# Attention of a four-phase tower on one core: masking after the exponential, spread norm work and transfers, and shared maximum tiles

## The chip, the cores and the metric

The kernel runs on 1 core of one Trainium2 chip (trn2). The metric is the device time of one execution in microseconds (us); lower is better. The program is one launch of four phases that follow one another: a token mixer (names tok_), a Mamba block (mb_), attention (at_) and a mixture of experts (mo_). The change lies in the attention alone.

## What is computed

The reference runs the four blocks on 8 images of 3137 tokens (padded to 3200 in scratch) with 64 features. The part that matters here is the attention: layer norm and RMS norm of the input, queries in 4 heads and keys and values in 2 (each shared by two query heads) of 16 features, rotary embedding, and then, for each head,

```
scores = q @ k.T * 16 ** -0.5            # 3200 x 3200 per head
scores = where(key > query, -inf, scores)  # causal
out    = softmax(scores) @ v
x2     = x + out @ wo.T
```

Only the blocks on and below the diagonal are computed. Queries and keys are split into bfloat16 parts which are stacked on 96 rows, so that one bfloat16 matmul gives a score at nearly float32 precision.

## The kernel before, in words

`attn_phase` (L1057) works image by image (8 images, pairs in a hardware loop of three rounds, and the last two images behind it). The 3200 tokens are 25 blocks of 128, and 7 stages j of 512 queries each (the last has 128). The transposed scores of stage j are made step by step: for j < 6 a step e is one block of 128 keys (k) and one kv head, 8(j+1) steps in all; for j = 6 it is three or four blocks of keys. That makes 8, 16, 24, 32, 40, 48 and 16 steps, 184 per image (`steps_of`, L1080; SOFF holds the first step of each stage: 0, 8, 24, 48, 80, 120, 168). In what follows "step s" counts within an image.

In a step TensorE writes the scores of two heads to two banks of PSUM (`transposed`, L1482, matmuls of L1500, with a ring of 3 banks ST), ScalarE takes the exponential of each into E (`exponential`, L1659, line L1666, a ring of 4), and TensorE multiplies with V in every second step, for the pair of steps before (`times_v`, L1506, line L1519). The last 8 steps of a stage j < 6, and the last 2 of stage 6, cross the diagonal: there only the columns from the diagonal on are computed (512, 384, 256, 128 wide), and a second matmul (L1503, identity times `mask_k`) adds -1e30 where the key lies after the query.

The exponential needs the maximum of each query over its keys, found beforehand: maximum tiles (`tile`, L1470 on TensorE, L1783 on VectorE) are scores of 128 queries by up to 512 keys, in a ring of 3 banks MX. VectorE reduces each (L1793), and one reduce per 128 queries (L1796) joins them. TILES lists them: for each block i of queries, each head h, the chunks c of 512 keys, 364 per image; the diagonal chunk gets a mask by L1479. `share` (L1124) deals them to the steps: LEAD = 96 are ahead when an image begins, and up to step EVEN = 112 they go at (336 - 96) / 112 = 2.14 a step, from there on at 124 / 72 = 1.72 a step, which includes the next image's first 96. At the end of a stage the maxima are transposed (`turn_max`, L1463), split in two by ScalarE (L1657) and VectorE (L1801) and carried by two transfers of SyncE's queue into rows 96 and 97 of QS (L1348, L1349). The first score of the next stage waits for them (L1487).

Beside that, each image prepares the next. The order is written out by step number, the same on every engine:
- norms: VectorE sums at steps 2 and 12 (`moment`, L1755), GpSimd works at steps 2 and 12 (`norms`, L1963, with two power operations L1978 and L1987 and four wide products), ScalarE squares at step 10.
- transposes at TR0 = 32, projections with rotary embedding of 7 groups at QK0 = 44, 48, 59, 63, 67, 76, 80 (Q at s, its rotated partner at s + 2, splits on GpSimd at s + 3, s + 5, s + 7), values at V0 = 91.
- stacking: SyncE's queue waits for the splits of four (then seven) groups and issues 36 transfers (`stack`, L1338, L1305 and L1310), at QK0[3] + 8 = 71 and QK0[6] + 8 = 88.

The end of a stage j - 1 is worked off in stage j: sums at e = 4 (L1527), reciprocals at e = 4 to 7 (L1807, VectorE), `divide` at e = 8 on GpSimd (L2007), `out_proj` at e = PROJ_AT = 9 on TensorE (L1529, line L1533), the residual and the store behind it. The prologue (L1588) computes the first image's preparation and its LEAD tiles.

GpSimd's program for an image, in the order in which its queue runs it:

```
                            if j > 0 and e == PROJ_AT - 1:
                                divide(Task(where, b, f"DEN{j - 1}"), b * NJ + (j - 1))
                            if not last:
                                for n, at in ((0, 0), (1, 10)):
                                    if s == LN0 + at:
                                        norms(b + 1, 1 - par, n)
```

## Time and profile before

| what | value |
|---|---|
| median of 3 runs | 7196.84 us (7195.9 to 7203.32) |
| profiled execution, its own time | 7193.1 us |
| its span | 7191.3 us |
| busy in the span: TensorE (PE) | 6393.3 us, 89% |
| weight loads (PEld) | 2893.1 us, 40% |
| VectorE (DVE) | 5636.5 us, 78% |
| ScalarE (ACT) | 4051.2 us, 56% |
| GpSimd (POOL) | 3124.1 us, 43% |
| mean granted clock of TensorE | 0.95 |

The profile is of one execution. The busy time of a matmul in it is modelled and includes the way through the pipeline, so a busy TensorE is not one at its peak: the distance from one start to the next tells more. The attention runs from about 3363 us to 6070 us of the span. A row of a window gives its bounds, its length, for each engine the busy time and (x) the number of instructions in the order PE, PEld, DVE, ACT, POOL (or of the one engine whose line is asked for), then TensorE's granted clock, the share of the DMA engines and GB/s. A timeline row gives start, length, engine, line, operation, output and input, and in brackets the idle time ahead of it and what ended it. A group row gives busy time and mean ns of one. A "wait" row names the engine that waited, the instruction behind the wait, and what released it.

### The profile page before, as it was taken

To read this page: it belongs to the slowest core of one execution; us is meant where nothing else is said; L and a number is where in the kernel's file an instruction comes from. 1 tells how busy PE (TensorE), PEld (TensorE's weight loads), DVE (VectorE), ACT (ScalarE), POOL (GpSimd) and SP (SyncE) were. 2 spreads that over 40 slices of the span, in tenths; PEclk is the share of its full clock that TensorE was granted. 3 is DMA by queue.
4 is the path that set the end of the run, shared out by engine and by line. 5 is a ranking of instruction groups with operands and counts; after the bars stand their busy time and mean duration, and the time that the engine had idled before them with its cause. 6 is when DMAs were issued, how large, how long until landed. Compare 5 with 4: busy or idle time off the path is not lost. (4 is left out here: it accounts for less than half of the span.)

```text
span 7191.3 us, 112814 instructions
## 1 busy us (share of the span) xinstructions
PE 6393.3 (89%) x32836; PEld 2893.1 (40%) x32836; DVE 5636.5 (78%) x8275; ACT 4051.2 (56%) x6177; POOL 3124.1 (43%) x2234
## 2 busy tenths in 40 slices
PE   7888888888888888887898989889898998999999
PEld 3334444444444444444333334333333333333333
DVE  3338999999999999996878777777777784666766
ACT  4446666666666666663365656555555666545454
POOL 2118888888888888886212020211111100111111
PEclk9988999999999999998799999999999999999999
DMA  7515555556555555554110110101010100000000
GB/s 112 82 38 202 204 200 192 204 195 205 196 200 195 200 192 203 196 200 124 27 24 10 23 20 18 21 12 25 9 25 8 24 4 17 18 18 18 18 20 14
DMA packets 383790, 667.35 MB, mean 93 GB/s; under 512 B 251890, under 2 KB 261818, under 8 KB 383002
## 3 DMA queue, kind: packets, MB, share of 16 engines
q1 hardware_dynamic: 375442, 642.85, 28.7%
q0 software_dynamic: 3840, 12.85, 1.1%
q10 hardware_dynamic: 3912, 4.59, 0.3%
q8 instruction: 266, 4.36, 0.3%
q14 instruction: 330, 2.70, 0.1%
HBM read 591.41 MB, written 38.85 MB: 88 GB/s over the span
## 5 line engine op out<-in xcount | busy, mean ns | idle before, releaser
L1666 ACT ACTIVATE at_E<-at_ST 128x512 f32<-128x512 f32 (+3 forms) x2944 | 1414.8, 550 | 1086.6 <-PE at_ST L1500 691.4
L1793 DVE TENSOR_REDUCE at_pm<-at_MX 128x1 f32<-128x512 f32 (+3 forms) x2912 | 1683.5, 623 | 368.1 <-PE at_MX L1476 244.6
L1027 POOL TENSOR_TENSOR mb_hc<-mb_hs,mb_cs 128x785 f32<-128x785 f32 x1024 | 1745.6, 1715 | 377.7 <-DVE mb_hs L962 346.0
L726 PE MATMUL mb_PY<-mb_hc,mb_ident 128*128 128x512 f32 (+1 forms) x4096 | 1526.0, 509 | 0.0
L962 DVE TENSOR_TENSOR_SCAN mb_hs<-mb_dA,mb_carry,mb_PB 128x785 f32<-128x785 f32 x576 | 1065.7, 1850 | 90.6 <-DVE mb_PB L946 30.5
L1476 PE MATMUL at_MX<-at_KS,at_QS 96*128 96x512 bf16 (+3 forms) x2912 | 1063.8, 372 | 71.8 <-DVE at_pm L1793 53.8
L1500 PE MATMUL at_ST<-at_QS,at_KS 98*128 98x512 bf16 (+3 forms) x3488 | 945.4, 331 | 85.1 <-DMA at_QS<-at_m 71.2
L726 PEld LDWEIGHTS mb_PY<-mb_hc,mb_ident 128*128 128x128 f32 x4096 | 759.3, 197 | 627.8 <-issue 521.1
L946 DVE TENSOR_TENSOR mb_PB<-mb_du,mb_PB 128x785 f32<-128x785 f32 x768 | 738.4, 961 | 81.4 <-PE mb_PB L713 69.7
L1519 PE MATMUL at_PO<-at_E,at_V 128*32 128x512 f32 (+3 forms) x6976 | 716.4, 498 | 14.3 <-ACT at_O L1673 14.1
L2009 POOL TENSOR_TENSOR at_Y<-at_O,at_rec 128x512 f32<-128x512 f32 (+1 forms) x56 | 64.6, 1153 | 1484.4 <-DVE at_rec L1807 1484.4
L863 ACT ACTIVATE mb_dA<-mb_dt,mb_a_neg 128x785 f32<-128x785 f32 x768 | 697.5, 941 | 5.6 <-issue 2.7
L713 PE MATMUL mb_PB<-mb_bc,mb_sel 96*128 96x512 bf16 (+1 forms) x1536 | 393.1, 338 | 303.1 <-DVE mb_hs L962 300.1
L1476 PEld LDWEIGHTS at_MX<-at_KS,at_QS 96*128 96x128 bf16 x2912 | 294.0, 101 | 758.2 <-DVE at_pm L1793 565.7
L2477 DVE TENSOR_TENSOR mo_hh<-mo_S,mo_H 128x1024 f32<-128x1024 f32 x300 | 365.8, 1220 | 253.1 <-PE mo_H L2264 171.1
L863 ACT ACTIVATE mb_PB<-mb_dt,mb_a_neg 128x785 f32<-128x785 f32 x256 | 234.3, 915 | 557.7 <-DVE mb_hs L962 557.6
L2359 ACT ACTIVATE mo_S<-mo_H 128x1024 f32<-128x1024 f32 x300 | 307.4, 1025 | 386.4 <-PE mo_H L2251 382.7
L1021 POOL TENSOR_TENSOR mb_dBs<-mb_du,mb_bs 128x785 f32<-128x785 f32 x256 | 473.9, 1851 | 0.1
L1500 PEld LDWEIGHTS at_ST<-at_QS,at_KS 98*128 98x128 bf16 x3488 | 315.3, 99 | 383.9 <-ACT at_E L1666 160.3
L962 DVE TENSOR_TENSOR_SCAN mb_hs<-mb_PB,mb_carry,mb_dBs 128x785 f32<-128x785 f32 x192 | 351.7, 1832 | 9.0 <-ACT mb_PB L863 8.9
L962 DVE TENSOR_TENSOR_SCAN mb_hs<-mb_dA,mb_PB 128x785 f32<-128x785 f32 x192 | 343.8, 1791 | 12.6 <-ACT mb_dA L863 1.8
L2251 PE MATMUL mo_H<-mo_f,mo_wf 64*128 64x512 f32 x1200 | 341.1, 643 | 0.0
(296 smaller groups left out, 8284.2 us busy)
## 6 DMA issues: line engine op xcount, KB each, us to landing
mb_cs<-scratch_bc_rows SPq DMA_DIRECT2D x512, 785.0 KB, 4.2
mb_bs<-scratch_bc_rows SPq DMA_DIRECT2D x256, 392.5 KB, 4.0
tok_img<-in_x_dram SPq DMA_DIRECT2D x16, 784.0 KB, 14.1
at_QS<-at_parts SPq DMA_DIRECT2D x192, 52.0 KB, 2.2
at_QS<-at_parts SPq DMA_DIRECT2D x192, 48.0 KB, 2.1
mo_x<-scratch_x SPq DMA_DIRECT2D x50, 128.0 KB, 2.4
mo_h<-scratch_h SPq DMA_DIRECT2D x50, 128.0 KB, 2.5
mb_G<-scratch_g_rows SPq DMA_DIRECT2D x32, 197.2 KB, 5.4
```

Source lines behind the costliest of these rows:

```text
L713: mm = pe.matmul(PB[n % 2][:, lo:hi], sel[:, n, :], bc[u % 2][:, lo:hi], start=True, stop=True)
L726: mm = pe.matmul(PY[:, lo:hi], ident[:], hc[n % KB][:, lo:hi], start=False, stop=n == S - 1, skip_group_check=True)
L863: act.activation(dst, dt[k][:], ACT.Exp, scale=a_neg[k][:, n:n + 1]).then_inc(dA_r, 1)
L946: dve.tensor_tensor(PB[n % 2][:, 0:N], du[u % 2][:], PB[n % 2][:, 0:N], ALU.mult).then_inc(dB_r, 1)
L962: dve.tensor_tensor_scan(hs[n % KB][:], *terms, 0.0 if u < 2 else carry[k][:, n:n + 1], ALU.mult, ALU.add).then_inc(h_r, 1)
L1021: pool.tensor_tensor(dBs[at % 2][:], du[u % 2][:], bs[at % 2][:], ALU.mult).then_inc(dBs_r, 1)
L1027: pool.tensor_tensor(hc[n % KB][:], hs[n % KB][:], cs[:, n % KB, :], ALU.mult).then_inc(hc_r, 1)
L1476: mm = pe.matmul(MX[k][:, 0:w], QS[par][0:96, h, i * P:i * P + P], KS[par][0:96, h // 2, 512 * c:512 * c + w], start=True, stop=not diag)
L1500: mm = pe.matmul(dst, KS[par][:, kv, k * P:k * P + P], QS[par][:, h, a:a + w], start=True, stop=not diag)
L1519: mm = pe.matmul(PO[32 * h:32 * h + 32, oa:oz], V[par][:, k, kv, :], src[:, hh, a:z], start=k == 0, stop=k == min(4 * j + 3, NB - 1), skip ...
L1666: act.activation(E[(SOFF[j] + e) % 4][:, hh, a:z], ST[ring(par, 2 * (SOFF[j] + e) + hh, 2 * NSI)][:, a:z], ACT.Exp, scale=SC).then_inc(e_r, 1)
L1793: dve.tensor_reduce(pm[:, i % 4, h, c:c + 1], MX[ring(par, TOFF[j] + n, NTI)][:, 0:w], AX.X, ALU.max).then_inc(mx_r, 1)
```

## The change

- The mask of the transposed scores goes: no L1503, no `mask_k`. Instead GpSimd clears the entries above the diagonal in E after the exponential (`clear_future`): a product on 128x1 and an `affine_select` over 2 heads x 128 columns, once for each of the 50 steps of an image that cross the diagonal. `times_v` waits for `masked` instead of `e_r` in these steps.
- Maximum tiles: where i is a multiple of 4, the diagonal chunk is 128 wide for each head; the four heads now share a bank, with one mask matmul of 512 columns, four matmuls of 128, one reduce with 4 results. 364 tiles per image become 343; LEAD goes from 96 to 100. With TOFF[6] = 318 that is (318 - 100) / 112 = 1.95 tiles a step up to step 112, then 125 / 72 = 1.74.
- Norm work in three pieces on GpSimd, at steps 9, 24 and 33 (the second power and R in the last); sums of VectorE at 8 and 19, ScalarE's square at 13.
- The preparation of the next image comes later: TR0 = 42, V0 = 99, QK0 = 59, 63, 67, 75, 79, 91, 95.
- Stacking is written as six pieces of 6 transfers, at steps 83, 86, ... 98 and 103, 105, ... 113, with the wait for GpSimd ahead of the first piece alone.

The diff, cut to its core:

```diff
+    def crossing(j, e):
+        for n, (k, off) in enumerate(STEPS[j][e][1]):
+            if k >= 4 * j:
+                return n * P if off is None else off
+        return None
...
-    TILES = [[(i, h, c, min(512, P * (i + 1) - 512 * c)) for i in range(4 * j, min(4 * j + 4, NB))
-              for h in range(NH) for c in range(i // 4 + 1)] for j in range(NJ)]
+    def tiles_of(i):
+        last = i // 4
+        if i % 4:
+            return [(i, h, c, min(512, P * (i + 1) - 512 * c)) for h in range(NH) for c in range(last + 1)]
+        return [(i, h, c, 512) for h in range(NH) for c in range(last)] + [(i, None, last, P)]
+    TILES = [[t for i in range(4 * j, min(4 * j + 4, NB)) for t in tiles_of(i)] for j in range(NJ)]
...
-    LEAD = 96
+    LEAD = 100
...
-    LN0, TR0, V0 = 2, 32, 91
+    MOMENT_AT, SQUARE_AT, NORM_AT = (8, 19), 13, (9, 24, 33)
+    TR0, V0 = 42, 99
...
-    QK0 = [44, 48, 59, 63, 67, 76, 80]
+    QK0 = [59, 63, 67, 75, 79, 91, 95]
+    STACK0 = (QK0[3] + 8, QK0[6] + 8)
...
-                def stack(gb, par, half):
-                    ng = 4 if half == 0 else NG
-                    sp.wait_ge(r_pool, gb * (3 * NG) + 3 * ng + 3)
-                    for a in range(6):
-                        stack_part(sp, par, half, a, "q", stacked[par])
-                        stack_part(sp, par, half, a, "k", stacked[par])
+                def stack(gb, par, half, a):
+                    if a == 0:
+                        ng = 4 if half == 0 else NG
+                        sp.wait_ge(r_pool, gb * (3 * NG) + 3 * ng + 3)
+                    stack_part(sp, par, half, a, "q", stacked[par])
+                    stack_part(sp, par, half, a, "k", stacked[par])
...
-                                if s == QK0[3] + 8:
-                                    stack(b + 1, 1 - par, 0)
-                                if s == QK0[6] + 8:
-                                    stack(b + 1, 1 - par, 1)
+                                for half in range(2):
+                                    for a in range(6):
+                                        if s == STACK0[half] + (3, 2)[half] * a:
+                                            stack(b + 1, 1 - par, half, a)
...
+                    if h is None:
+                        of_heads = MX[k][:].rearrange("p (h t) -> p h t", h=NH)
+                        pe.matmul(of_heads, identb[:], mask_q[:].unsqueeze(1).to_broadcast([P, NH, P]), start=True, stop=False)
+                        for h in range(NH):
+                            mm = pe.matmul(of_heads[:, h, :], QS[par][0:96, h, i * P:i * P + P],
+                                           KS[par][0:96, h // 2, i * P:i * P + P], start=False, stop=h == NH - 1)
+                        mm.then_inc(mx_w, 1)
+                        return
...
                         mm = pe.matmul(dst, KS[par][:, kv, k * P:k * P + P], QS[par][:, h, a:a + w],
-                                       start=True, stop=not diag)
-                        if diag:
-                            mm = pe.matmul(dst_bank[:, dd:dd + P], identb[:], mask_k[:], start=False, stop=True)
+                                       start=True, stop=True)
...
-                    pe.wait_ge(e_r, b * (2 * NSI) + 2 * (SOFF[j] + e + 2) + 4)
+                    crossed = crossings(j, e + 1)
+                    if crossed > crossings(j, e - 1):
+                        pe.wait_ge(masked, b * 2 * NB + crossed + 1)
+                    else:
+                        pe.wait_ge(e_r, b * (2 * NSI) + 2 * (SOFF[j] + e + 2) + 4)
...
+                    if h is None:
+                        dve.tensor_reduce(pm[:, 0, :, c], bank[:].rearrange("p (h t) -> p h t", h=NH), AX.X, ALU.max).then_inc(mx_r, 1)
...
+                def clear_future(b, j, e):
+                    g = b * NSI + (SOFF[j] + e)
+                    a = crossing(j, e)
+                    rows = E[(SOFF[j] + e) % 4][:, :, a:a + P]
+                    pool.wait_ge(masked, b * 2 * NB + crossings(j, e))
+                    pool.wait_ge(e_r, 2 * g + 2 + 4)
+                    pool.tensor_tensor(pad[:], half_neg[:, 0:1], half_neg[:, 0:1], ALU.mult)
+                    pool.affine_select(rows, rows, [[0, 2], [1, P]], ALU.is_ge, zero, base=0, channel_multiplier=-1).then_inc(masked, 1)
...
+                            if crossing(j, e) is not None:
+                                clear_future(b, j, e)
                             if j > 0 and e == PROJ_AT - 1:
                                 divide(Task(where, b, f"DEN{j - 1}"), b * NJ + (j - 1))
                             if not last:
-                                for n, at in ((0, 0), (1, 10)):
-                                    if s == LN0 + at:
+                                for n, at in enumerate(NORM_AT):
+                                    if s == at:
                                         norms(b + 1, 1 - par, n)
```

`crossings(j, e)` counts the steps of an image that cross the diagonal, up to step e of stage j.

## Rows read from the trace of the kernel before

**Rows 1.** The page, its first line.

```profile
span 7191.3 us, 112814 instructions
```

**Rows 2.** Line L1336, one load per image: count, durations in ns, first and last start.

```profile
L1336 SPq DMA_DIRECT2D at_X<-scratch_h x7: 393/399/746, 3465.6 to 5470.2; - x7
```

**Rows 3.** Windows of the fourth image: its stages j = 1, 3, 5.

```profile
4492.70:4532.10 39.40, 28.90 (x171) 11.93 (x169) 25.82 (x44) 17.15 (x35) 16.68 (x10) 0.83 0.02 5
...
4574.20:4641.40 67.20, 56.10 (x326) 20.60 (x324) 51.37 (x91) 36.72 (x76) 17.29 (x17) 0.95 0.17 32
...
4710.50:4778.50 68.00, 66.26 (x445) 24.10 (x444) 50.13 (x101) 48.08 (x98) 1.28 (x1) 1.00 0.01 3
```

**Rows 4.** Windows of the last image: its stages j = 1, 3, 5.

```profile
5812.20:5839.40 27.20, 24.51 (x170) 10.14 (x169) 23.59 (x42) 15.50 (x34) 1.26 (x1) 1.00 0.02 6
...
5877.40:5927.20 49.80, 48.52 (x305) 16.88 (x304) 45.31 (x80) 32.04 (x66) 1.27 (x1) 1.00 0.01 3
...
5987.90:6049.10 61.20, 54.21 (x337) 14.68 (x335) 12.44 (x23) 47.82 (x98) 1.28 (x1) 1.00 0.01 3
```

**Rows 5.** Waits within the attention, total us, times, longest.

```profile
PEld at_MX L1476 <- DVE at_pm L1793: 565.4, 910, 2.7
...
PE at_ST L1500 <- DMA at_QS<-at_m: 71.2, 7, 10.8
PE at_MI L1533 <- POOL at_Y L2009: 70.5, 15, 8.4
...
PE at_MX L1476 <- DVE at_pm L1793: 53.8, 101, 2.4
```

**Rows 6.** Timeline of the fourth image around step 17.

```profile
4509.21 2.31 ACT L1666 ACTIVATE at_E<-at_ST 128x512 f32<-128x512 f32 x4 [3.38 <-PE at_ST L1503]
...
4511.33 4.33 POOL L1987 TENSOR_TENSOR at_stt<-at_stt,at_half_neg 128x25 f32<-128x25 f32 x1
...
4518.70 1.26 POOL L2009 TENSOR_TENSOR at_Y<-at_O,at_rec 128x512 f32<-128x512 f32 x1
...
4520.11 1.94 PE L1533 MATMUL at_MI<-at_w_o,at_Y 128*128 128x64 f32 x8 [8.02 <-POOL at_Y L2009]
```

**Rows 7.** Window just after that wait.

```profile
4520.10:4525.10 5.00, 4.99 (x21) 3.38 (x21) 2.12 (x4) 1.43 (x4) 0.00 (x0) 0.50 0.12 26
```

**Rows 8.** Timeline of SyncE's queue in the fourth image, both bursts.

```profile
4614.60 2.47 SPq L1305 DMA_DIRECT2D at_QS<-at_parts  x4
...
4638.28 0.65 SPq L1348 DMA_DIRECT2D at_QS<-at_m  x1
...
4656.97 2.45 SPq L1305 DMA_DIRECT2D at_QS<-at_parts  x4
```

**Rows 9.** Timeline of TensorE at the start of stage j = 4.

```profile
4640.84 1.03 PE L1500 MATMUL at_ST<-at_QS,at_KS 98*128 98x512 bf16 x2 [9.98 <-DMA at_QS<-at_m]
```

**Rows 10.** Windows, exponentials of steps 103 to 119 and 112 to 119.

```profile
4686.20:4710.60 24.40, 15.55 (x35) 1.00 0.00 1
4700.30:4710.60 10.30, 6.15 (x16) 1.00 0.00 1
```

**Rows 11.** Timeline of TensorE, a key mask and the matmul behind it.

```profile
4527.01 0.22 PE L1503 MATMUL at_ST<-at_mask_k,at_identb 128*128 128x128 bf16 x1
4527.07 0.27 PE L1500 MATMUL at_ST<-at_QS,at_KS 98*128 98x256 bf16 x1
```

**Rows 12.** Groups by form in the fourth image, VectorE's maxima.

```profile
L1793 DVE TENSOR_REDUCE at_pm<-at_MX 128x1 f32<-128x512 f32 x289 | 185.3, 680 | 39.5 <-PE at_MX L1476 35.1 <-PE at_MX L1479 2.4
...
L1793 DVE TENSOR_REDUCE at_pm<-at_MX 128x1 f32<-128x128 f32 x28 | 7.7, 280 | 2.7 <-PE at_MX L1479 2.6
```

**Rows 13.** Groups by form on GpSimd, whole trace.

```profile
L2554 POOL TENSOR_TENSOR mo_res<-mo_x,mo_h 128x256 f32<-128x256 f32 x50 | 36.5, 730 | 0.0
...
L2543 POOL TENSOR_TENSOR mo_mean<-mo_ssum,mo_eps 128x4 f32<-128x4 f32 x50 | 10.2, 203 | 753.2 <-DVE mo_ssum L2404 753.2
...
L2532 POOL MEMSET mo_wf<- 128x256 f32 x2 | 0.6, 312 | 2.8 <-POOLq L1313 2.8
```

More of the change, by code:

```diff
@@ L1093, in attn_phase, with crossings @@
     STEPS = [steps_of(j) for j in range(NJ)]
+    def crossing(j, e):
[3 more added lines that the diff above has]
+        return None
+    def crossings(j, e):
+        return (sum(crossing(q, f) is not None for q in range(j) for f in range(len(STEPS[q])))
+                + sum(crossing(j, f) is not None for f in range(e + 1)))
     NS = [len(s) for s in STEPS]
@@ L1222, in attn_phase @@
         mask_q = sb("mask_q", [P, P], BF16)
-        mask_k = sb("mask_k", [P, P], BF16)
+        pad = sb("pad", [P, 1])
         den_sel = sb("den_sel", [P, P])
@@ L1279, in attn_phase @@
         st_w = sem("st_w")
-        e_r = sem("e_r")
+        e_r, masked = sem("e_r"), sem("masked")
         pv_w = sem("pv_w")
@@ L1594, in _ @@
                         project_half(g, 1)
-                pe.wait_ge(consts_in, 64)
+                pe.wait_ge(consts_in, 48)
                 pe.wait_ge(half_stacked[0], PER // 2)
@@ L1613, in _ @@
                 act.dma_start(ident[:], d["ident"]).then_inc(weights_in, 16)
-                for dst, name in ((identb, "ident_bf16"), (mask_q, "mask_queries"), (mask_k, "mask_keys"), (den_sel, "sum_selector")):
+                for dst, name in ((identb, "ident_bf16"), (mask_q, "mask_queries"), (den_sel, "sum_selector")):
                     act.dma_start(dst[:], d[name]).then_inc(consts_in, 16)
@@ L1686, in image @@
                             if not last:
-                                if s == LN0 + 8:
+                                if s == SQUARE_AT:
                                     square(b + 1)
@@ L1785, in tile @@
                     m = gb * NTI + (TOFF[j] + n)
-                    if h == 0 and c == 0:
+                    if n == 0 or TILES[j][n - 1][0] < i:
                         if i == 0:
@@ L1792, in tile @@
                     dve.wait_ge(mx_w, m + 1)
-                    dve.tensor_reduce(pm[:, i % 4, h, c:c + 1], MX[ring(par, TOFF[j] + n, NTI)][:, 0:w], AX.X, ALU.max).then_inc(mx_r, 1)
-                    if h == NH - 1 and c == i // 4:
+                    bank = MX[ring(par, TOFF[j] + n, NTI)]
+                    if h is None:
+                        dve.tensor_reduce(pm[:, 0, :, c], bank[:].rearrange("p (h t) -> p h t", h=NH), AX.X, ALU.max).then_inc(mx_r, 1)
+                    else:
+                        dve.tensor_reduce(pm[:, i % 4, h, c:c + 1], bank[:, 0:w], AX.X, ALU.max).then_inc(mx_r, 1)
+                    if h in (None, NH - 1) and c == i // 4:
                         dve.wait_ge(mx_r, m + 1 + 3)
@@ L1840, in image @@
                             if not last:
-                                for n, at in ((0, 0), (1, 10)):
-                                    if s == LN0 + at:
+                                for n, at in enumerate(MOMENT_AT):
+                                    if s == at:
                                         moment(b + 1, n)
@@ L1903, in _ @@
             def _(pool):
+                zero = pool.to_reg(0.0)
+                pool.memset(pad[:], 0.0).then_inc(masked, 1)
                 pool.memset(half_neg[:], -0.5)
@@ L1968, in bc @@
                         return stt[:, k, a:z].unsqueeze(2).to_broadcast([P, z - a, C])
-                    pool.wait_ge(n_dve, gb * 2 + n + 1 + 2)
+                    if n < 2:
+                        pool.wait_ge(n_dve, gb * 2 + n + 1 + 2)
                     if n == 0:
@@ L1985, in norms @@
                         pool.tensor_tensor(stt[:, 7, :], stt[:, 6, :], norm_consts[:, 2, :], ALU.add).then_inc(n_pool, 1)
+                    if n == 2:
                         pool.wait_ge(n_pool, c + 8)
@@ L2018, in image @@
                             if not last:
-                                for n, at in ((0, 0), (1, 10)):
-                                    if s == LN0 + at:
+                                for n, at in enumerate(NORM_AT):
+                                    if s == at:
                                         norms(b + 1, 1 - par, n)
```

2 lines of the change are left out of this document (removed).

## The prediction

> **What bounds the kernel now.** I read the page, the windows of two images stage by stage, the waits and then timelines. The span is 7191.3 us [rows 1], the profiled execution took 7193.1 us and the median shown is 7196.8 us, 3.7 us more. The loads of seven images start from 3465.6 to 5470.2 us, 334 us apart [rows 2]; the last image prepares no other one. Comparing the two kinds of image is the most useful view. Stage 1 takes 39.4 us in the fourth image and 27.2 us in the last, stage 3 takes 67.2 and 49.8, stage 5 takes 68.0 and 61.2 [rows 3, 4]. In the last image's stages 1 and 3 TensorE is busy for 24.5 of 27.2 and 48.5 of 49.8 us, VectorE for 23.6 and 45.3: both nearly full, and TensorE's weight loads wait for VectorE's maxima 910 times, 565 us in all, though its matmuls idle for that only 53.8 us [rows 5]. So both set the pace together. In stage 5 VectorE has room (50.1 of 68.0 us) and ScalarE's exponentials matter too: with 78 fewer VectorE instructions the stage is only 6.8 us shorter [rows 3, 4].
>
> On top stand two stalls in each preparing image. First, the output projection of stage 0 waits for GpSimd: 8.02 us at 4520.11, since the division stands in GpSimd's queue behind the norm work, whose second power alone takes 4.33 us [rows 6]. All such waits make 70.5 us in 15: seven of 8.0 and eight short ones of 1.8 at the images' ends [rows 5]. Second, the first score of stage 4 waits for the transfer of its maxima: 9.98 us at 4640.84 [rows 9], 71.2 us in 7 [rows 5]. The two maxima transfers begin at 4638.28, behind a burst of 36 stacking transfers that began at 4614.60 [rows 8]. After a stall the granted clock is 0.50, the lower of the two levels (1.2 of 2.4 GHz), for a window of 5 us in which TensorE is busy for 4.99 us [rows 7]; stage 1 has 0.83 and stage 3 has 0.95, the last image's have 1.00 [rows 3, 4].
>
> **The change, part by part.**
>
> *Norms in pieces.* The division of stage 0 is at step 16. The first piece is now at step 9, the second, with one power, at step 24 and the third, with the other, at step 33, one step behind the next division. By the rows' durations they last 3, 8 and 7 us; the next division is seven or eight steps (over 10 us) behind the first two, the transposes are nine behind the third. VectorE's sums and ScalarE's square move with it, same count. All 7 stalls of 8.0 us go: **-56**. What is late next: at step 16 GpSimd now first clears. The second of the four exponentials that begin at 4509.21 ends about 4510.3 [rows 6]; clear 0.9 and division 1.26 give 4512.6, and TensorE stood ready at 4512.1 (4520.11 less 8.02). 0.6 us, eight images: **+5**.
>
> *Preparation later, stacking later.* Stage 4's maxima are now queued at step 73, before the first piece at 83, so the 7 waits go: **-71**. But the pieces are paced by nothing. SyncE's queue has one wait, ahead of the first piece; the other five follow by issue alone. The second set therefore is still a burst, from about step 103, and the maxima for stage 5 (queued at step 113) stand behind all 36. From the first burst: 4614.60 to the released score at 4640.84 is 26.2 us [rows 8, 9]. The time to step 120: the second burst began at 4656.97 [rows 8], where step 88's exponentials stood, so now with step 103's; steps 103 to 119 last 24.4 us [rows 10], and the score leads its exponential by about 0.6, so 24.1 us are there. That is 2.1 short; the section gets about 1 us shorter by fewer tiles and masks and 0.6 longer by the clears. I take 2.5 us for seven images, **+17.5**, ends 0 and 5 each. Stacking is needed for the next image's first tile at step 126 or so, behind the same wait. Projections and transposes are only moved; their steps avoid the bank's other users as before.
>
> *Clock.* Fourteen stalls go and with each about 5 us at 0.50 [rows 7]. At full clock that work would take 2.5 us less if TensorE alone set the pace; I take 2.0: **-28**, ends 0 and -35. To a new wait of 2.5 us I charge no clock.
>
> *Key masks.* 800 matmuls go. From a mask's start to the next start are 0.06 us (4527.01 to 4527.07) [rows 11], though it is listed with 0.22: 80 per image lie in stages 0 to 4, 4.8 us.
>
> *Maximum tiles.* A reduce of 128 takes 0.28 us, of 512 0.68 [rows 12]; four in one bank I cost as the latter. Up to step 112 an image no longer has the 16 tiles of block 12 (12 of 512, 4 of 128) and merges 8 narrow ones to 2: VectorE 12 x 0.68 + 4 x 0.28 + 8 x 0.28 - 2 x 0.68 = 10.2 us less; TensorE 12 x 0.22 + 4 x 0.12 and nothing for the merged (same columns), 3.1 us less, and with the masks 8 us. Both must shrink, so the smaller counts: 8 us in eight images, **-64**; ends -82 (VectorE sets it) and -38 (masks alone). From step 112 on block 12 comes back as 12 wide tiles and a merged one: TensorE +3.0 less 1.2 for 20 masks, VectorE +7 us but it has 18 us of room in stage 5 [rows 3]. That is +1.8 in seven images, **+13**. In the prologue, where VectorE is alone in setting the pace, 12 x 0.68 + 0.68 less 1.3 for merging 12 into 3: **+7.5** once.
>
> *Clears.* 400, each a product on 128x1 and a select over 256 elements. No such select is in the trace. From below a memset of 128x256, 0.31 us, from above a product of two 128x256 inputs, 0.73; the small one is like 128x4, 0.20 [rows 13]. I take the middle, 0.52, since the select reads one input but must choose: c = 0.85 us with its hand-offs. GpSimd's power costs 0.17 us an element (4.33 on 25) [rows 6], so the upper end is not safe, see below. Pace: eight clears make 6.8 us, and eight diagonal steps last 10.3 us [rows 10]; the splits among steps 72 to 79 add about 3.5 us. Latency: TensorE multiplies one pair behind. When it gets there, one exponential (0.3 to 0.6 us), a score and a tile have passed since the needed one, 0.5 to 0.9 us against 0.95. Four pairs per stage lose 0 to 0.4 each; some of it is time in which TensorE waits for a maximum anyway. 0.6 per stage, six stages, eight images: **+29**; ends 0 and +70. At an image's end the last product follows its exponentials directly: 1.0 us each, **+8**.
>
> Sum: -56 + 5 - 71 + 17.5 - 28 - 64 + 13 + 7.5 + 29 + 8 = -139. 7193.1 - 139 = 7054, and 3.7 more on the median's scale: **7058 us**.
>
> **The rivals.**
>
> A, slower: GpSimd becomes the pace on the diagonal. Eight clears of c against 10.3 us, 6.25 such stretches per image. Without clear costs the gain is 139 + 42 = 181 us, 22.6 per image, 3.6 per stretch: it decides from c = (10.3 + 3.6) / 8 = 1.74 us. At four times the product's rate ((0.73 - 0.20) / 252 = 2.1 ns an element, so 2.15 us for 256) c is 2.5 with the small product and the hand-offs, and the time 50 x (20.0 - 10.3) - 181 = +304, some 7501 us. For it: the power's rate; against: the other GpSimd rows. 0.08.
> A rule speaks for it: the Trainium skill, "GPSIMD Engine Reference", Performance versus the Vector engine, puts a data-dependent branch at about 12 cycles per element; as an estimate 256 x 12 at its 1.2 GHz are 2.6 us, so c = 2.9 and about 7661 us, and no row here shows it.
>
> B, the select is at 1.1 us, c at 1.45: 8 x 1.45 exceeds 10.3 by 1.3, 65 us in all, and latency doubles in part (+20): -54, 7143 us. 0.15.
>
> C, the change doesn't do what it says of the transfers: still a burst, and the wait of 10 us merely moves from step 80 to 120. That is 7 x 7.5 + 14 of clock more: 7124 us. Against it: 24 of the 26 us are covered [rows 8, 10]. 0.07.
>
> D, VectorE sets the early pace and its waits hide the clears: -18 - 29 more, 7011 us. For it the 565 us of rows 5. 0.12.
>
> **How the numbers follow.** The sum has 0.58. From D below (7005) to B above (7145) leaves out A and little more. A measurement of this kernel can tell about 0.2%, 14 us. Faster: the sum, C, D and nine tenths of B, 0.90; same 0.02; slower 0.08.
>
> **What would show it.** In the profile after: no wait of L1533 above 2 us in stage 1; no wait for at_m at stage 4 but one of 1 to 5 us at stage 5, with SyncE's 36 transfers still back to back; granted clock near 1.00 in stages 1 and 3; GpSimd's select near 0.5 us; stages 1 and 3 of a preparing image near 29 and 55 us. A select above 1.4 us, or diagonal stretches longer than 11 us, would make the prediction wrong.

## The result, and the profile after

The changed kernel takes 7036.0 us (median of 4 runs, 7028.08 to 7042.62), the kernel before 7200.08 us (4 runs with the later one): ratio 0.9772, 95% interval 0.9755 to 0.9788. The profiled execution took 7039.57 us, 153.5 us less than the profiled one of before, against the 139 us of the sum. As will be seen, that closeness owes something to terms that cancel.

The page of the changed kernel: span, TensorE's busy row and its granted clock by fortieths of the span.

```profile
span 7037.8 us, 111965 instructions
...
PE 6376.1 (91%) x31868; PEld 2837.4 (40%) x31868; DVE 5611.8 (80%) x8107; ACT 4038.5 (57%) x6177; POOL 3339.4 (47%) x3035
...
PEclk9998999999999999999699999999999999999999
```

The 0.6 in the 20th slice is the attention's prologue. From there on a slice of 176 us shows 0.9 throughout, too coarse to see a stretch of 10 us; for that take the stages. Windows of the changed kernel's fourth image, stages 1, 3, 4 and 5 (columns as in [rows 3]):

```profile
4432.02:4460.15 28.13, 23.74 (x149) 8.61 (x148) 26.43 (x42) 16.80 (x35) 9.16 (x21) 1.00 0.03 6
4497.67:4552.91 55.24, 53.75 (x300) 18.80 (x299) 47.67 (x82) 35.12 (x74) 16.98 (x28) 1.00 0.02 4
4552.91:4628.02 75.11, 73.62 (x402) 28.95 (x401) 55.32 (x93) 43.48 (x90) 16.75 (x27) 0.91 0.28 52
4628.02:4696.83 68.81, 67.36 (x436) 23.96 (x435) 55.29 (x102) 47.91 (x99) 5.64 (x17) 1.00 0.01 3
```

Stage 1 fell from 39.4 to 28.1 us and stage 3 from 67.2 to 55.2 [rows 3], both at clock 1.00 now; in four of the seven preparing images stage 1 is still at 0.94 and takes 29.6 to 29.8 us. Stage 5 is 0.8 us longer, and stage 4 is the surprise: 75.1 us at a granted clock of 0.91, where the kernel before needed 69.1:

```profile
4641.40:4710.50 69.10, 67.96 (x422) 27.38 (x420) 56.22 (x95) 42.41 (x86) 7.16 (x6) 0.97 0.15 29
```

The last image, stages 1, 3 and 5, which answer to [rows 4]:

```profile
5666.53:5692.39 25.86, 23.33 (x150) 8.54 (x149) 22.95 (x40) 15.24 (x35) 5.59 (x17) 1.00 0.03 7
5728.59:5776.16 47.57, 46.33 (x282) 15.28 (x281) 42.73 (x72) 31.74 (x66) 5.64 (x17) 1.00 0.02 4
5834.68:5895.11 60.43, 52.91 (x321) 14.00 (x320) 11.67 (x20) 47.79 (x98) 5.37 (x17) 1.00 0.02 3
```

1.3, 2.2 and 0.8 us less. An image that prepares another is some 22 us shorter (308.5 on average against 330.4 from first exponential to first exponential), the last one 8 us. On average over the seven preparing images stages 0 to 6 went from 13.8, 39.7, 42.1, 67.4, 69.1, 67.9 and 30.3 us to 10.7, 29.0, 37.5, 55.3, 74.5, 68.9 and 32.6: three stages are longer than before, stage 4 most, and the short stage 6 at the image's end by 2.3 us.

The waits within the attention; total us, times and the longest, which answer to [rows 5]:

```profile
PEld at_MX L1504 <- DVE at_pm L1825: 510.8, 870, 2.0
...
PE at_MX L1504 <- DVE at_pm L1825: 41.9, 74, 1.5
...
PE at_MI L1561 <- POOL at_Y L2045: 18.9, 16, 1.8
...
PEld at_PO L1547 <- POOL at_E L2055: 12.8, 33, 1.2
...
PE at_ST L1526 <- DMA at_QS<-at_m: 1.5, 2, 1.3
```

The wait of the output projection for GpSimd is down from 70.5 us with 8.4 at most to 18.9 with 1.8 at most: only short ones are left, none of them in stage 1. The wait for the maxima transfers is gone at stage 4. At stage 5, where I had forecast 2.5 us in each of seven images, it comes in two images only, the second (1.29 us) and the seventh (0.26):

```profile
4009.21 0.60 PE L1526 MATMUL at_ST<-at_QS,at_KS 98*128 98x512 bf16 x2 [1.29 <-DMA at_QS<-at_m]
```

GpSimd's clears hold up a weight load of line L1547 33 times, for 12.8 us in all, and a matmul eight times, once at the end of each image, for 4.1 us. GpSimd's two new groups (busy us, mean ns), and VectorE's reduce of four heads at once:

```profile
L2055 POOL TENSOR_SCALAR_AFFINE_SELECT at_E<-at_E 128x256 f32<-128x256 f32 x400 | 162.5, 406 | 0.2
...
L2054 POOL TENSOR_TENSOR at_pad<-at_half_neg 128x1 f32<-128x1 f32 x400 | 77.1, 193 | 1096.1 <-ACT at_E L1694 1084.6 <-POOL at_E L2055 9.7
```

```profile
L1823 DVE TENSOR_REDUCE at_pm<-at_MX 128x4 f32<-128x512 f32 x56 | 38.1, 680 | 6.4 <-PE at_MX L1499 5.2
```

The select takes 0.41 us, the small product 0.19, so a clear is 0.60 us and a little for hand-offs, where I had taken 0.85. The shared reduce takes the 0.68 us of any 512 columns, as costed. SyncE's queue in the fourth image, at the second set of stacking transfers:

```profile
4597.80 2.41 SPq L1325 DMA_DIRECT2D at_QS<-at_parts  x4
4600.25 1.23 SPq L1330 DMA_DIRECT2D at_KS<-at_parts  x2
...
4621.86 0.64 SPq L1368 DMA_DIRECT2D at_QS<-at_m  x1
```

All 36 of this set are still issued back to back from 4597.80 on, and the maxima follow at 4621.86, 24 us later: the pieces are pieces in the program's order only.

### The profile page after: what moved, and what is told of

It reads as the page before. It is cut to its first block and busy times, and to the rows that moved or that the text cites. A ratio compares the mean times of both kernels' runs of the same rounds, so it can differ in the third digit from the quotient of the medians.

```text
span 7037.8 us, 111965 instructions
## 1 busy us (share of the span) xinstructions
PE 6376.1 (91%) x31868; PEld 2837.4 (40%) x31868; DVE 5611.8 (80%) x8107; ACT 4038.5 (57%) x6177; POOL 3339.4 (47%) x3035
## 3 DMA queue, kind: packets, MB, share of 16 engines
q1 hardware_dynamic: 375442, 642.85, 29.8%
## 5 line engine op out<-in xcount | busy, mean ns | idle before, releaser
L1825 DVE TENSOR_REDUCE at_pm<-at_MX 128x1 f32<-128x512 f32 (+2 forms) x2688 | 1622.3, 651 | 251.8 <-PE at_MX L1504 206.1
L1504 PE MATMUL at_MX<-at_KS,at_QS 96*128 96x512 bf16 (+2 forms) x2688 | 1031.9, 388 | 51.6 <-DVE at_pm L1825 41.9
L1547 PE MATMUL at_PO<-at_E,at_V 128*32 128x512 f32 (+3 forms) x6976 | 724.7, 502 | 20.3 <-ACT at_O L1701 16.0
L2054 POOL TENSOR_TENSOR at_pad<-at_half_neg 128x1 f32<-128x1 f32 x400 | 77.1, 193 | 1096.1 <-ACT at_E L1694 1084.6
L1504 PEld LDWEIGHTS at_MX<-at_KS,at_QS 96*128 96x128 bf16 x2688 | 274.7, 102 | 692.5 <-DVE at_pm L1825 511.2
```

Of the source, the lines that this page charges most:

```text
L1504: mm = pe.matmul(MX[k][:, 0:w], QS[par][0:96, h, i * P:i * P + P], KS[par][0:96, h // 2, 512 * c:512 * c + w], start=True, stop=not diag)
L1547: mm = pe.matmul(PO[32 * h:32 * h + 32, oa:oz], V[par][:, k, kv, :], src[:, hh, a:z], start=k == 0, stop=k == min(4 * j + 3, NB - 1), skip ...
L1825: dve.tensor_reduce(pm[:, i % 4, h, c:c + 1], bank[:, 0:w], AX.X, ALU.max).then_inc(mx_r, 1)
```

## The experiments

All changes are against the changed kernel unless said otherwise; each is timed against the kernel before on the same chip, and ratios are of those. Five things were asked: what each removed stall was worth; why stage 4 got longer; whether the masks or the clears cost what I had put; what the tiles gave; from which price on the clears decide.

**The stalls.** `old_norms`: 

```diff
-    MOMENT_AT, SQUARE_AT, NORM_AT = (8, 19), 13, (9, 24, 33)
+    MOMENT_AT, SQUARE_AT, NORM_AT = (2, 12), 10, (2, 12, 12)
```

> The changed kernel with the norm work back at the old steps (sums at 2 and 12, square at 10, GpSimd's pieces at 2, 12 and 12), all else as changed. If the division behind the norm work was what cost 8 us per image, its wait in stage 1 comes back seven times with some 2 us of half clock each: 7 x 10 = 70 us slower than the changed kernel (7036), some 7106 us, ratio to before 0.987. Rival, the division would have come in time anyway, or the clears are what holds it: within 15 us of 7036.

7123.5 us, ratio 0.9899 (0.9882 to 0.9915): 87 us slower than the changed kernel's 7036, 91 by the ratios. TensorE's output projection of stage 0 in the fourth image:

```profile
4504.74 1.51 PE L1561 MATMUL at_MI<-at_w_o,at_Y 128*128 128x64 f32 x6 [9.11 <-POOL at_Y L2045]
```

The wait is back, and stage 1 takes 38.9 us in that image, 10.8 more. Two things came that were not expected: stage 0 takes 15.0 to 16.6 us in the preparing images instead of some 10.5, where the first piece, at step 2, now stands ahead of the clears of steps 3 to 7; and stage 4 is about 4 us shorter in most (near 70.5 us), as the half clock that lengthens it (more below) is missing in six of seven images. There the wait at stage 5 shows in all seven, 0.6 to 2.2 us each; first the sum, then the fourth image:

```profile
PE at_ST L1526 <- DMA at_QS<-at_m: 9.8, 7, 2.2
...
4678.43 0.60 PE L1526 MATMUL at_ST<-at_QS,at_KS 98*128 98x512 bf16 x2 [1.55 <-DMA at_QS<-at_m]
```

So this run is no clean measure of the cut, but it shows that the forecast wait exists where stage 4 runs at full clock.

`norms_alone` is the kernel before with that part, GpSimd's third piece included, and with the transposes five steps later, so that they follow the norms:

```diff
-    LN0, TR0, V0 = 2, 32, 91
+    MOMENT_AT, SQUARE_AT, NORM_AT = (8, 19), 13, (9, 24, 33)
+    TR0, V0 = 37, 91
```

> The kernel before with one part of the change alone: norm work in three pieces at 9, 24 and 33, square at 13 and sums at 8 and 19 (transposes at 37 instead of 32, so that they follow the norms). The seven waits of 8 us for the division go, with some 4 us of half clock each (old_norms cost 91 us, 13 per image, with some of it by the norms ahead of the clears): 56 to 84 us faster than before, 7125. Rival: the two parts overlap and the stall before the maxima grows; less than 40 us.

7140.8 against 7197.0 us, ratio 0.9926 (0.9910 to 0.9943): 56 us faster, the low end. Its windows of stages 1 and 2 in the fourth image:

```profile
4469.75:4499.17 29.42, 24.99 (x170) 10.29 (x169) 27.04 (x45) 17.03 (x35) 9.12 (x6) 1.00 0.03 6
4499.17:4544.74 45.57, 40.36 (x253) 15.78 (x252) 37.61 (x66) 23.83 (x51) 12.85 (x9) 1.00 0.02 4
```

Stage 1 is 10.0 us shorter than in [rows 3], at clock 1.00, as expected. Stage 2 is 3.5 us longer than before:

```profile
4532.10:4574.20 42.10, 39.33 (x254) 15.83 (x253) 37.36 (x66) 24.06 (x50) 2.12 (x2) 1.00 0.02 4
```

TensorE is busy for only 1.0 us more of it. With the transposes at step 37 they meet the transposing of the maxima and the first projections, and TensorE waits for VectorE between them:

```profile
4529.03 0.60 PE L1468 MATMUL at_MI<-at_ident,at_negm 128*4 128x128 f32 x4 [1.46 <-DVE at_T L1768]
...
4533.26 0.66 PE L1446 MATMUL at_MI<-at_ident,at_cen_pairs 128*128 128x128 f32 x4 [1.37 <-DVE at_m L1802]
```

The changed kernel has the projections later and doesn't show this: its stage 2 is 37.5 us. So the cut itself is worth 10 us per image, as in the prediction's terms, and the run as a whole 8.

`old_prep`:

```diff
-    TR0, V0 = 42, 99
+    TR0, V0 = 37, 91
...
-    QK0 = [59, 63, 67, 75, 79, 91, 95]
+    QK0 = [44, 48, 59, 63, 67, 76, 80]
...
-                                        if s == STACK0[half] + (3, 2)[half] * a:
+                                        if s == STACK0[half]:
```

> The changed kernel with the projections, the values and the stacking at the old steps (QK0, V0 = 91, stacking in two goes at 71 and 88; the transposes at 37), all else as changed. If the stacking burst in front of the maxima of stage 4 cost 10 us per image, that wait comes back: +71 and +14 of clock; against that the 14 us of half clock behind the values at step 99, which the trace of the changed kernel shows in most images and the old one did not, go away, -30 to -40. Together +50, some 7086 us. Rival, the burst is covered now, since the steps of stage 3 are shorter or the maxima are not late: 7000 us.

7097.0 us, ratio 0.9859 (0.9843 to 0.9876): 61 us slower than 7036, expected 50. The first score of stage 4:

```profile
4591.40 1.03 PE L1526 MATMUL at_ST<-at_QS,at_KS 98*128 98x512 bf16 x2 [10.22 <-DMA at_QS<-at_m]
```

The wait is there, 74.3 us in seven. Stage 3 of that image takes 65.2 against 55.2 us, and stage 4 takes 66.7 against 75.1: of the 10.0 us that the old timing loses in one it wins back 8.4 in the other. What is left of the 61 us is for the most part in stage 2, 43.4 us against 37.5: the projections stand there again, next to transposes at step 37.

`stack_once_105` (with the values at 105, next paragraph) issues each set in one go:

```diff
-                                        if s == STACK0[half] + (3, 2)[half] * a:
+                                        if s == STACK0[half]:
```

> Values at 105, and each set of 36 stacking transfers in one go at 83 and 103, as in the kernel before, instead of six pieces. The pieces are paced by nothing but SyncE's issue, so the trace should be the same but for the store that now stands behind the first set: 7003 within 10 us, no wait for the maxima. If the pieces were what took the maxima's wait away, it shows at stage 5, 5 us or more per image: 7040.

7005.4 us, ratio 0.9739 (0.9722 to 0.9755), against 7002.8 and 0.9732 with the pieces: the same, and no wait for the maxima. Only the later start ends the stall; writing the set in pieces does nothing.

**Stage 4 and the values.** In the changed kernel's fourth image TensorE goes from the last projections into the value matmuls, 32 and 18 of 32 columns:

```profile
4584.79 1.10 PE L1472 MATMUL at_MI<-at_T,at_w_qk 128*96 128x512 f32 x2
...
4588.59 3.82 PE L1480 MATMUL at_MI<-at_w_v,at_T 128*128 128x32 f32 x32
...
4597.62 4.05 PE L1480 MATMUL at_MI<-at_w_v,at_T 128*128 128x32 f32 x18
```

The second batch takes 4.05 us for 18 where the first took 3.82 for 32. A window that begins behind the first batch:

```profile
4592.20:4606.00 13.80, 13.80 (x53) 6.48 (x52) 6.21 (x10) 5.07 (x9) 1.15 (x1) 0.51 0.22 41
```

13.8 us at 0.51, without a stall. Such a stretch stands there in all seven images, for 3.4 us in the second and seventh and for 13.7 or 17.1 in the others. The kernel before has its values at 4664.58 and 4671.01, and a window over them is at full clock:

```profile
4664.00:4680.00 16.00, 16.00 (x115) 8.93 (x108) 10.20 (x18) 6.61 (x13) 0.00 (x0) 1.00 0.39 76
```

So it isn't the value matmuls as such. Over the seven images stage 4 lasts 70.7 to 76.8 us at a clock of 0.98 down to 0.89; the second and the fifth image (TensorE busy, clock):

```profile
3937.90:4009.60 71.70, 68.92 (x403) 0.98 0.29 55
...
4867.20:4944.00 76.80, 75.31 (x404) 0.89 0.28 51
```

`values_105`:

```diff
-    TR0, V0 = 42, 99
+    TR0, V0 = 42, 105
```

> The changed kernel with the value projections at steps 105 and 107 instead of 99 and 101, six steps later, further from the last projections at 95 and 97. The trace of the changed kernel has 3 to 17 us of granted clock 0.5 behind step 99 in seven images, 82 us in all, and stage 4 lasts 70.7 to 76.7 us, by image as that stretch is long. If it is the crowding of the float32 projections and values that brings it, it goes: stage 4 near 69 us, 25 to 40 us faster than 7036, so some 7003. Rival, the values alone bring it: the half clock moves to step 105 and the time stays within 10 us. Second rival: values behind step 103 let the wait for the maxima of stage 5 appear, no gain.

7002.8 us (7002.1 to 7004.5), ratio 0.9732 (0.9716 to 0.9748): 33 us faster than the changed kernel, 29 by the ratios. Stage 4 of the fourth image, 68.6 us there and in each of the other six but for 0.1:

```profile
4539.06:4607.67 68.61, 67.12 (x402) 26.19 (x401) 55.05 (x93) 43.03 (x90) 16.76 (x27) 1.00 0.31 57
```

Eight steps between the last projection and the first values keep the clock here, two did not. That isn't a rule: `stack_once_105` has 3.4 us of half clock in stage 4 of one image (70.2 us), and `key_mask_105` and `old_tiles_105` below have it in most images, with the values at the same steps. `values_105` is, with `stack_once_105`, the fastest kernel of the study that computes the whole, and its interval lies below the 0.9755 at which the changed kernel's begins.

`values_130`:

```diff
-    TR0, V0 = 42, 99
+    TR0, V0 = 42, 130
```

> The changed kernel with the values at steps 130 and 132, in stage 5, which is the longest and where the last image's trace shows TensorE waiting for ScalarE (60.4 us for 42 us of columns). Preparing images have the next one's tiles there and wait little, so the values should cost there what they cost in stage 4: 7003, within 10, as values_105. If stage 5 has room, 6985. If the clock falls there, 7036.

7043.7 us, ratio 0.9790 (0.9773 to 0.9806), the third and worst of the three. The wait at stage 5, in two images of the changed kernel, is here in all seven:

```profile
PE at_ST L1526 <- DMA at_QS<-at_m: 24.3, 7, 3.8
```

24.3 us in seven, 3.5 each: the first score of stage 5 waits for its maxima behind the second burst. With the values out of stage 4 (66.7 us) nothing fills the time until the 36 transfers are through. Stage 5 is 76.7 us long at a clock of 0.96:

```profile
4623.74:4700.40 76.66, 75.92 (x486) 29.84 (x485) 56.05 (x102) 48.36 (x98) 5.66 (x17) 0.96 0.01 3
```

**Masks and clears.** `key_mask` puts the mask back on TensorE and leaves the clears out:

```diff
                         mm = pe.matmul(dst, KS[par][:, kv, k * P:k * P + P], QS[par][:, h, a:a + w],
-                                       start=True, stop=True)
+                                       start=True, stop=k < 4 * j)
+                        if k >= 4 * j:
+                            dd = n * P if off is None else off
+                            mm = pe.matmul(dst_bank[:, dd:dd + P], identb[:], mask_k[:], start=False, stop=True)
...
-                            if crossing(j, e) is not None:
-                                clear_future(b, j, e)
```

> The changed kernel with the key mask back on TensorE (800 matmuls) and no clears on GpSimd, all else as changed. By the prediction's terms the masks cost 0.06 us each, 46 us, and the clears 42 (29 latency, 8 image ends, 5 division): within 5 us, 7040. The trace of the changed kernel has a select of 0.41 us, and stages of the last image that are no longer on the diagonal, so I now take the clears at 10 us: 30 to 40 us slower than 7036, some 7071. Rival: the clears cost more than the masks, 7015 or less.

7033.8 us, ratio 0.9772 (0.9751 to 0.9794), just that of the changed kernel. My revised expectation fell, but the run is mixed: stage 4 took 70.0 to 72.7 us in six of its seven preparing images, so the half clock behind the values cost it less. That led to kernels with the values at 105, and the comparison with `values_105`. `key_mask_105` is the same edit:

> Values at 105 as in values_105 (7003), and the key mask back on TensorE with no clears. In the run key_mask the time was that of the changed kernel, but its clock behind step 99 was at 0.5 in three images only, against seven in the changed kernel, so the two terms were mixed. By the undisturbed stages of that trace (last image 1.9 us longer, stages 1, 2, 3 and 5 of a preparing one 0.3, 0.5, 0.5 and 0.8 us longer) moving the mask gains about 2.5 us per image: 7003 + 20 = 7023. The prediction's terms (46 for the masks, 42 for the clears) say 7007. If the clears hide fully, 7003 + 46 = 7049.

7031.9 us, ratio 0.9780 (0.9764 to 0.9796): 29 us slower than `values_105`, 35 by the ratios, between the 7023 and the 7049 expected. `no_mask_105` has neither:

```diff
-                            if crossing(j, e) is not None:
-                                clear_future(b, j, e)
...
-                    crossed = crossings(j, e + 1)
-                    if crossed > crossings(j, e - 1):
-                        pe.wait_ge(masked, b * 2 * NB + crossed + 1)
-                    else:
-                        pe.wait_ge(e_r, b * (2 * NSI) + 2 * (SOFF[j] + e + 2) + 4)
+                    pe.wait_ge(e_r, b * (2 * NSI) + 2 * (SOFF[j] + e + 2) + 4)
```

> Values at 105, no clears and no key masks: this kernel leaves out the masking of the future keys in the scores that are multiplied with V. What it is faster than values_105 (7003) is what the clears cost on the path. By the prediction 42 us, 6961; by my reading of the traces (masks 46, net 20) 26 us, 6977; if the clears hide, 7003. Against key_mask_105 it shows what the masks cost: 46 us by the distance of starts.

6987.9 us, ratio 0.9722 (0.9706 to 0.9738): 44 us below `key_mask_105`, and 15 below `values_105`, whose interval overlaps this one. The stages tell more. Stages 2, 3 and 4 of the last image, first with the clears (`values_105`), then with nothing (`no_mask_105`), then with the key mask (`key_mask_105`):

```profile
5655.00:5691.20 36.20, 35.36 (x217) 11.96 (x216) 32.73 (x57) 23.48 (x50) 5.63 (x17) 1.00 0.02 5
5691.20:5738.78 47.58, 46.33 (x282) 15.29 (x281) 42.73 (x72) 31.74 (x66) 5.64 (x17) 1.00 0.02 4
5738.78:5797.29 58.51, 57.20 (x343) 18.31 (x342) 51.14 (x86) 39.87 (x83) 5.63 (x17) 1.00 0.01 3
```

```profile
5642.34:5678.55 36.21, 35.37 (x217) 11.97 (x216) 32.76 (x57) 23.48 (x51) 1.27 (x1) 1.00 0.02 5
5678.55:5726.12 47.57, 46.33 (x282) 15.29 (x281) 42.74 (x72) 31.74 (x67) 1.27 (x1) 1.00 0.02 4
5726.12:5784.63 58.51, 57.19 (x343) 18.30 (x342) 51.16 (x86) 39.87 (x82) 1.27 (x1) 1.00 0.01 3
```

```profile
5684.99:5721.57 36.58, 35.75 (x233) 13.13 (x232) 32.84 (x58) 23.64 (x50) 1.27 (x1) 1.00 0.02 5
5721.57:5769.79 48.22, 46.97 (x298) 16.36 (x297) 42.91 (x73) 31.91 (x67) 1.28 (x1) 1.00 0.02 4
5769.79:5829.03 59.24, 57.93 (x359) 19.44 (x358) 51.38 (x87) 40.07 (x82) 1.27 (x1) 1.00 0.01 3
```

With and without clears the stages are equal to 0.02 us, though each has 16 instructions of GpSimd fewer in the second fence, two for each of eight clears: in these stages they are hidden. In the fourth image too stages 2 to 5 are 37.5, 55.1 or 55.2, 68.6 and 68.8 us in both. At the end of an image they are not, since the last product follows the last exponentials directly. The last image, with the clears and with nothing:

```profile
5876.56 1.08 PE L1547 MATMUL at_PO<-at_E,at_V 128*32 128x128 f32 x32 [0.97 <-POOL at_E L2055]
```

```profile
5863.20 1.08 PE L1544 MATMUL at_PO<-at_E,at_V 128*32 128x128 f32 x32 [0.28 <-ACT at_E L1691]
```

0.7 us more; from the last exponential's end to the next image's first exponential it is 0.65 us more on average. Eight times that, some 5 us (an estimate), is the price of the clears. The other 10 of the 15 us lie in the first stage and at the images' ends, where the length of the half-clock stretches varies by image and by execution, and I don't assign them. The masks cost 0.4, 0.6 and 0.7 us in these three stages. 80 masks of 0.06 [rows 11] would be 4.8 us in five stages; about 2 are seen in the last image. In preparing images it is 0.5, 0.5, 2.4 and 0.8 us in stages 2 to 5, the 2.4 of stage 4 with a clock of 0.98; in one image, the third, stage 4 even takes 75.9 us at 0.91.

`clear_slow_4_105` and `clear_slow_8_105` make a clear longer:

```diff
-                    pool.tensor_tensor(pad[:], half_neg[:, 0:1], half_neg[:, 0:1], ALU.mult)
+                    pool.tensor_tensor(pad[:], norm_consts[:, 2, 0:4], half_neg[:, 0:4], ALU.pow)
```

(with 8 for 4 in the second, and `pad` as wide).

> Values at 105, and the small product ahead of each select is a power on 128x4, 1.02 instead of 0.19 us: a clear takes 1.45 instead of 0.65 us. The prediction's formula: eight clears of 1.45 against 10.3 us of diagonal steps, 1.3 us over in 50 stretches is 65, and 20 of latency: 7003 + 85 = 7088. If the slack on the diagonal is larger (splits and waits aside the pace is the steps'), 7020 to 7040.

> As before with a power on 128x8, about 1.8 us: a clear takes 2.25 us, above the 1.74 us from which the prediction's rival A has the whole change slower than the kernel before. The formula: 50 x (8 x 2.25 - 10.3) = 385 us, so 7003 + 385 = 7388, slower than before by 2.6%. If the diagonal has more room than that, below 7200.

7104.9 us, ratio 0.9879 (0.9862 to 0.9895), and 7413.3 us, ratio 1.0308 (1.0290 to 1.0325): 102 and 410 us above `values_105`, where the formula said 85 and 385. The first clear has the price assumed, 1.46 us from one start to the next. The second hasn't: the power on 128x8 takes 1.64 us and not the 1.8 of the estimate, and the clear 2.09.

```profile
L2054 POOL TENSOR_TENSOR at_pad<-at_norm_consts,at_half_neg 128x8 f32<-128x8 f32 x400 | 654.8, 1637 | 953.8 <-ACT at_E L1694 916.5 <-POOL at_E L2055 30.8
```

At 2.09 the formula gives 50 x (16.7 - 10.3) = 320 us, 90 less than measured, so that 385 came so near by an error in the price; it has no term for the clock, which is 0.93 over this run's span against 0.95 in `values_105`. TensorE's matmuls now wait for the select within the stages too, first in the one run, then in the other:

```profile
PE at_PO L1547 <- POOL at_E L2055: 93.7, 127, 2.3
```

```profile
PE at_PO L1547 <- POOL at_E L2055: 250.3, 185, 3.5
```

**The tiles.** `old_tiles_105`:

```diff
-        if i % 4:
+        if True:
             return [(i, h, c, min(512, P * (i + 1) - 512 * c)) for h in range(NH) for c in range(last + 1)]
...
-    LEAD = 100
+    LEAD = 96
```

> Values at 105, and the maximum tiles of before: no shared banks, 364 tiles, LEAD = 96. By the prediction's terms (TensorE's 3.1 us per image early, 3.0 back late, 7.5 in the prologue) nothing changes: 7003 within 5. By the last image of key_mask, which differs from the kernel before in the tiles alone and is 6.4 us shorter in stages 0 to 5, less about 2 in stages 5 and 6 of the preparing images and 7.7 in the prologue, the old tiles cost 6.4 x 8 - 2 x 7 - 7.7 = 30 us: 7033. If VectorE's 10.2 us set the early pace, 7050 or more.

7039.1 us, ratio 0.9784 (0.9768 to 0.9800): 36 us slower than `values_105`. Stages 2, 3 and 4 of its last image:

```profile
5686.89:5724.48 37.59, 35.93 (x221) 12.32 (x220) 33.67 (x60) 23.49 (x51) 5.64 (x17) 1.00 0.02 5
5724.48:5773.91 49.43, 48.05 (x290) 15.63 (x289) 45.23 (x80) 31.85 (x66) 5.64 (x17) 1.00 0.02 3
5773.91:5834.04 60.13, 58.51 (x352) 18.87 (x351) 54.10 (x92) 39.99 (x83) 5.54 (x17) 1.00 0.01 3
```

1.4, 1.9 and 1.6 us more than in `values_105` above, 4.9 in all, while VectorE is busy for 0.9, 2.5 and 3.0 us more (6.4) and TensorE for 0.6, 1.7 and 1.3 (3.6). In the preparing images stages 0 to 4 are 1.6, 0.9, 1.5, 2.0 and 2.7 us longer on average, stage 4 at a clock of 0.95 to 1.00; stages 5 and 6, into which the new deal moves tiles, are 1.5 and 2.7 us shorter.

## Why the prediction held, and where its steps did not

The time lies inside the range and 22 us below the forecast. That it lies so near is in part luck, as several terms were off by more than that and cancel. By its own steps:

*Norms in pieces* (-56, and its share of the clock, -14): the mechanism is shown, the wait of 8 us is gone and `old_norms` brings it back. The size is right in stage 1, 10.0 us per image in `norms_alone`. That run as a whole gains 56 us and not 70 because its transposes, at step 37, crowd stage 2 by 3.5 us, which the changed kernel doesn't have.

*Stacking later* (-71 and -14): shown by `old_prep`; the wait comes back with the old timing, at the old step. Its 61 us are no measure of this term alone, since stage 2 (5.9 us) and the half clock in stage 4 change too.

*The new wait at stage 5* (+17.5) was 1.5 us in the changed kernel. The mechanism is right: the 36 transfers aren't paced, they take the time that I put, and the wait exists. What failed is the step "so now with step 103's", which lets the burst begin with that step's exponentials. Steps 103 to 119 take 24.1 us in the fourth image, against 24.4 before. But SyncE's wait is for GpSimd's last split and not for a step, and the burst begins right behind its end (4597.77), at 4597.80, while step 103's first exponential comes at 4603.94: the value matmuls of steps 99 and 101 and the half clock hold back TensorE's steps more than the splits. So 30.2 us were there instead of 24, enough for the burst. In the second and the seventh image, with only 3.4 us of half clock, the burst is 3.0 us ahead of step 103 and not 6.1 to 7.4, and there the wait shows, 1.29 and 0.26 us. In `old_norms`, where stage 4 is at full clock in six of seven images, it is 1.4 us on average, and without the values ahead of the burst or within it (`values_130`) 3.5, against the 2.5 forecast. So the values hid a part of it, and the unforeseen stretch of half clock the rest.

*Clock* (-28): the half clock behind the two stalls is gone, the windows show 1.00 in stages 1 and 3 (0.94 in stage 1 of four images). But a new stretch stands behind the values, and that had no place in the prediction at all. It is worth about 30 us by `values_105`, one of the two largest things missed. The images' ends had no term either: stage 6 of the preparing images is 2.3 us longer than before, 16 us in seven, at clocks of 0.84 to 1.00 against 0.96 to 1.00. How much of that is the clock and how much the tiles that now stand there isn't settled.

*Key masks* (-38 early, some 10 late): 44 us between `key_mask_105` and `no_mask_105` would seem to confirm it, yet of that only some 2 us per image, 15 in all, are seen in stages at full clock. The rest is in stage 4, at 0.98 or less in six of seven preparing images with the masks, and in the first and last stages, where the clock varies. That the total is near the forecast is luck.

*Maximum tiles* (by themselves -26 + 13 + 7.5, so -5): mis-sized. They give 36 us, by `old_tiles_105`, some of it through the clock of stage 4. I had let TensorE's smaller saving count, since "both must shrink"; in the last image's stages the 4.9 us of time lie between TensorE's 3.6 and VectorE's 6.4. VectorE's 10.2 us an image would have given about 61 in all; the truth lies between the two bounds that the prediction named.

*Clears* (+29 + 8 + 5, so 42): mis-sized. The 29 of the diagonal steps are nothing in the stages shown. The select takes 0.41 us instead of 0.52 and the gap that I computed for each pair was 0 to 0.4 us; with 0.25 less for a clear it closes. The 8 at the images' ends are some 5: there the last product does wait, 0.7 us more. The 5 for the division of stage 0 are nothing, as no output projection waits for GpSimd in stage 1 any more. In all that makes 5 us, and at most the 15 us of a difference whose intervals overlap.

So two terms, +42 for the clears and +17.5 for the new wait, were nearly absent, the tiles gave 31 more, and the values' clock took back some 30 of it. From the 139 us of the sum these corrections lead to about 190 (139 + 37 + 16 + 31 - 33), and 153.5 were measured. The parts were taken one at a time, each with its own stretches of half clock, and don't add up: some 35 us are not assigned, of which the longer stage 6 may be a part.

*Rival A* didn't occur, but its mechanism is shown: at c = 1.46 us the formula's 85 us were 102 and the kernel was still faster than before, at 2.09 us it was slower by 3%, and the 1.74 us named lie between. The formula's size is right at the first and 90 us too small at the second. The rule of the Trainium skill that I weighed, 12 cycles per element for a data-dependent branch ("GPSIMD Engine Reference", Performance versus the Vector engine), isn't what this select pays: 0.41 us for 256 elements, not 2.6. The same page of the Trainium skill (Performance pitfalls for Q7 kernels) has compare-and-select bodies at 2.03 or 1.03 cycles per element, by which, as an estimate, 256 elements at 1.2 GHz are 0.43 or 0.22 us. The select takes 0.21 us more than the product on one element (0.406 less 0.193), so the trace agrees with the second, if the product's time is taken for the part that doesn't grow with the elements. *Rival C*, the burst unchanged, is true of the transfers and `stack_once_105` shows that the pieces do nothing, but its wait was covered but for 1.5 us. *Rival D*, VectorE as the early pace, is half true, and its hidden clears are true but for the images' ends.

## What to carry to other kernels

Masking can be moved off a full TensorE to an engine that idles, as long as the time of a clear stays well below that of the step it belongs to: here 0.6 us in steps of 1.2 to 1.3 cost nothing but 0.7 us where an image ends and nothing else was left to do, 1.46 cost 100 us, and a threshold computed from the old trace beforehand fell between the price that left a gain and the one that left a loss. When independent work is moved in a written-out order, count it in every stretch it moves into, not only in the stretch that it leaves: it may fill a gap that a transfer needs, and here it did. Ask of a transfer what it really waits for: here it was the last split and not the step it is written at. Two transfers' sets in "pieces" on a queue that waits for nothing between them are one burst.

## What the hardware showed that I had not expected

Behind 32 small value matmuls that follow the float32 projections by two steps TensorE's clock was granted at 0.51 for 13.8 us without TensorE having idled; where they follow eight steps behind the projections (`values_105`) or nine (the kernel before), the same matmuls left it at 1.00. Over the seven images the stretch lasts 3.4 to 17.1 us. With the values at 105 but 800 more small matmuls (`key_mask_105`) stage 4 was below 1.00 in six of seven images, at 0.91 in one, and with the old tiles (`old_tiles_105`) in five, at 0.95 to 0.98. Which part of that activity makes it fall was not settled; `values_105` against the changed kernel shows only that the order of the same work moves it. GpSimd's select on two rows of 128 elements takes 0.41 us, 396 to 413 ns over 400 executions.
